# Local attention: the weighing by probabilities in tiles of four heads, with its denominators in another bank

## What was changed

Each `weigh` now takes four heads: eight matmuls by ones into `bank_7`, then eight by the first 32 and eight by the last 32 value columns of each head into the halves of `bank_o`, each head in a 32-column tile. Two weighings are left in a period, one behind each transposed score. A semaphore `den_mm` tells of the denominators; `bank_7` gets new waits before the projection of V, the first pair of norms and the second weighing. `set_oT` handles both halves at once, and the columns of `w_v` and rows of `w_o` are permuted on the host to fit.

```diff
@@ -816,7 +816,9 @@
                 last.then_inc(s_["qk_mm"], 1)
 
             def project_v(s, i, par):
-                if i == 0:
+                if i == 0 and live(s - 2):
+                    pe.wait_ge(s_["logd"], count(s - 2, 2, 1))
+                elif i == 0:
                     pe.wait_ge(s_["normed"], count(s, 4, 3))
                 if i == 1:
                     pe.wait_ge(s_["v"], count(s, 2, 0))
@@ -844,6 +846,8 @@
 
                 if pair == 1:
                     pe.wait_ge(s_["normed"], count(s, 4, 1))
+                elif live(s - 2):
+                    pe.wait_ge(s_["logd"], count(s - 2, 2, 0))
                 elif live(s - 1):
                     pe.wait_ge(s_["v"], count(s - 1, 2, 1))
                 for i in range(2):
@@ -908,23 +912,33 @@
                                             skip_group_check=True)
                 last.then_inc(s_["p_mm"], 1)
 
-            def weigh(s, c, par):
-
-                pe.wait_ge(s_["p"], count(s, 2, c // 2))
-                if c == 0:
-                    pe.wait_ge(s_["v"], count(s, 2, 1))
-                if c > 0 or live(s - 1):
-                    pe.wait_ge(s_["oT"], count(s, 4, c - 1))
-                for den in range(2):
+            def weigh(s, group, par):
+
+                pe.wait_ge(s_["p"], count(s, 2, group))
+                if group == 0:
+                    pe.wait_ge(s_["v"], count(s + 1 if live(s + 1) else s, 2, 1))
+                elif live(s + 2):
+                    pe.wait_ge(s_["normed"], count(s + 2, 4, 3))
+                if group > 0 or live(s - 1):
+                    pe.wait_ge(s_["oT"], count(s, 2, group - 1))
+
+                def head_tiles(dst, lhs, first):
                     for kt in range(2):
-                        for a in range(2):
-                            h = 2 * c + a
-                            src = g["probs"][:, h, 192:320] if kt else g["probs"][:, h, 0:192]
-                            lhs = g["ones"][:] if den else g["v"][par][:, kt, h * DB:(h + 1) * DB]
-                            dst = bank_o[64 * a:64 * a + 64, den * T + (128 if kt else 0):den * T + (256 if kt else 192)]
-                            last = nc.tensor.matmul(dst, lhs, src, start=(kt == 0 and den == 0), stop=(kt == 1),
-                                                    skip_group_check=True)
-                last.then_inc(s_["o_mm"], 1)
+                        for j in range(4):
+                            src = g["probs"][:, 4 * group + j, 192:320] if kt else g["probs"][:, 4 * group + j, 0:192]
+                            last = nc.tensor.matmul(dst[32 * j:32 * j + 32, (128 if kt else 0):(256 if kt else 192)], lhs(kt, j), src,
+                                                    start=(kt == 0 and first), stop=(kt == 1), skip_group_check=True)
+                    return last
+
+                def v_of(half):
+                    def lhs(kt, j):
+                        at = ((2 * group + half) * 4 + j) * 32
+                        return g["v"][par][:, kt, at:at + 32]
+                    return lhs
+
+                head_tiles(bank_7[:, 0:T], lambda kt, j: g["ones"][:], True).then_inc(s_["den_mm"], 1)
+                head_tiles(bank_o[:, 0:T], v_of(0), True)
+                head_tiles(bank_o[:, T:2 * T], v_of(1), False).then_inc(s_["o_mm"], 1)
 
             def transpose_max(s):
                 pe.wait_ge(s_["cut"], count(s, 5, 4))
@@ -939,7 +953,7 @@
                 last.then_inc(s_["mT_mm"], 1)
 
             def project_out(s, i, par):
-                pe.wait_ge(s_["oT"], count(s, 4, 3))
+                pe.wait_ge(s_["oT"], count(s, 2, 1))
                 if i == 1:
                     pass
                 elif live(s + 3):
@@ -960,14 +974,12 @@
                     transpose_max(p - 1)
                 if live(p):
                     repeat_norms(p, 1)
-                if live(p - 2):
-                    weigh(p - 2, 2, par)
                 if live(p + 1):
                     project_qk(p + 1, 2, 1 - par)
                 if live(p - 1):
                     score_t(p - 1, 0, 1 - par)
                 if live(p - 2):
-                    weigh(p - 2, 3, par)
+                    weigh(p - 2, 1, par)
                 if live(p):
                     project_v(p, 0, par)
                 if live(p + 1):
@@ -986,7 +998,6 @@
                     project_qk(p + 2, 0, par)
                 if live(p - 1):
                     score_t(p - 1, 1, 1 - par)
-                    weigh(p - 1, 1, 1 - par)
                 if live(p + 1):
                     repeat_norms(p + 1, 0)
                 if live(p - 2):
@@ -1075,11 +1086,13 @@
                                             bank_7[:, side * T:(side + 1) * T].unsqueeze(1).broadcast_to([128, 2, T]),
                                             ALU.mult).then_inc(s_["normed"], 1)
 
-            def set_oT(s, c, par):
-                dve.wait_ge(s_["invd"], count(s, 4, c))
-                if c == 0 and live(s - 2):
+            def set_oT(s, group, par):
+                dve.wait_ge(s_["invd"], count(s, 2, group))
+                dve.wait_ge(s_["o_mm"], count(s, 2, group))
+                if group == 0 and live(s - 2):
                     dve.wait_ge(s_["out_mm"], count(s - 2, 2, 1))
-                nc.vector.tensor_tensor(g["oT"][par][:, c, :], bank_o[:, 0:T], g["inv_den"][:], ALU.mult).then_inc(s_["oT"], 1)
+                nc.vector.tensor_tensor(g["oT"][par][:, 2 * group:2 * group + 2, :], bank_o[:].rearrange("p (h t) -> p h t", h=2),
+                                        g["inv_den"][:].unsqueeze(1).broadcast_to([128, 2, T]), ALU.mult).then_inc(s_["oT"], 1)
 
             def add_out(s):
 
@@ -1103,14 +1116,12 @@
                     row_max(p, 0, par)
                 if live(p - 1):
                     set_max(p - 1, 1 - par)
-                if live(p - 2):
-                    set_oT(p - 2, 2, par)
                 if live(p):
                     apply_norms(p, 1, par)
                 if live(p + 1):
                     rotate(p + 1, 2)
                 if live(p - 2):
-                    set_oT(p - 2, 3, par)
+                    set_oT(p - 2, 1, par)
                 if live(p - 3):
                     half_stats(p - 3)
                 if live(p + 1):
@@ -1125,8 +1136,6 @@
                     set_oT(p - 1, 0, 1 - par)
                 if live(p + 2):
                     rotate(p + 2, 0)
-                if live(p - 1):
-                    set_oT(p - 1, 1, 1 - par)
                 if live(p + 1):
                     apply_norms(p + 1, 0, 1 - par)
                 if live(p - 2):
@@ -1146,18 +1155,18 @@
             def exp_group(s, group):
                 act.wait_ge(s_["p_mm"], count(s, 2, group))
                 if live(s - 1):
-                    act.wait_ge(s_["o_mm"], count(s - 1, 4, 2 * group + 1))
+                    act.wait_ge(s_["o_mm"], count(s - 1, 2, group))
                 nc.scalar.activation(g["probs"][:, 4 * group:4 * group + 4, :], quad[:, :, 0:320], ACT.Exp).then_inc(s_["p"], 1)
 
-            def invert_den(s, c):
-
-                act.wait_ge(s_["o_mm"], count(s, 4, c))
-                if c > 0 or live(s - 1):
-                    act.wait_ge(s_["invd"], count(s, 4, c - 1))
-                nc.scalar.activation(g["log_den"][:], bank_o[:, T:2 * T], ACT.Ln).then_inc(s_["logd"], 1)
-                act.wait_ge(s_["logd"], count(s, 4, c))
-                if c > 0 or live(s - 1):
-                    act.wait_ge(s_["oT"], count(s, 4, c - 1))
+            def invert_den(s, group):
+
+                act.wait_ge(s_["den_mm"], count(s, 2, group))
+                if group > 0 or live(s - 1):
+                    act.wait_ge(s_["invd"], count(s, 2, group - 1))
+                nc.scalar.activation(g["log_den"][:], bank_7[:, 0:T], ACT.Ln).then_inc(s_["logd"], 1)
+                act.wait_ge(s_["logd"], count(s, 2, group))
+                if group > 0 or live(s - 1):
+                    act.wait_ge(s_["oT"], count(s, 2, group - 1))
                 nc.scalar.activation(g["inv_den"][:], g["log_den"][:], ACT.Exp, scale=-1.0).then_inc(s_["invd"], 1)
 
             def square(s, u):
@@ -1200,20 +1209,18 @@
             def set_v(s, i, par):
                 act.wait_ge(s_["v_mm"], count(s, 2, i))
                 if live(s - 2):
-                    act.wait_ge(s_["o_mm"], count(s - 2, 4, 3))
+                    act.wait_ge(s_["o_mm"], count(s - 2, 2, 1))
                 nc.scalar.activation(g["v"][par][:, i, :], bank_7[:], ACT.Copy).then_inc(s_["v"], 1)
 
             def period(p, par):
                 if live(p + 1):
                     square(p + 1, 1)
-                if live(p - 2):
-                    invert_den(p - 2, 2)
                 if live(p + 1):
                     square(p + 1, 2)
                 if live(p - 1):
                     exp_group(p - 1, 0)
                 if live(p - 2):
-                    invert_den(p - 2, 3)
+                    invert_den(p - 2, 1)
```

(10 more changed lines are left out.)

## The program it belongs to

```python
# dim 128, 8 heads of 64, window 64; q, k, v = split(shift_token(x) @ wqkv)
q = l2norm(q) * qs
k = l2norm(k) * ksc
q, k = rotary_xpos(q, k)
...
bq = q.reshape(b, h, w, WINDOW, d) * QK_SCALE
...
sim = jnp.einsum('bhwid,bhwjd->bhwij', bq, bk)
mask = (i < j) | (i > j + WINDOW) | (j == -1)
sim = jnp.where(mask, -jnp.finfo(sim.dtype).max, sim)
attn = jax.nn.softmax(sim, axis=-1)
out = jnp.einsum('bhwij,bhwjd->bhwid', attn, bv)
...
x = x + o @ wo
```

## The kernel as it stood

| what | value |
|---|---|
| time, median of 3 | 2597.31 us (2595.87 to 2602.07) |
| profiled execution | 2600.35 us, span 2598.7 us |
| TensorE matmuls | 2373.4 us busy, 91% |
| TensorE weight loads | 1847.1 us, 71% |
| VectorE / ScalarE / GpSimd | 63% / 53% / 37% |
| granted TensorE clock, mean | 0.962 |
| TensorE, 1750 to 2100 us | 348.80 of 350 us busy, clock 1.00 |
| `weigh`, V, whole run (L925) | 195.6 us busy in 2048 matmuls |
| `weigh`, ones, whole run (L925) | 182.7 us busy in 2048 matmuls |
| logarithm of denominators (L1157) | 256 times, 385 ns each |
| `oT` (L1082) | 256 times, 424 ns each |

### Its profile

How to read it: one execution, slowest core, us unless ns; L and a number is a source line. 1 busy time by engine, 2 the same in 40 slices (tenths; PEclk the granted TensorE clock), 3 DMA queues, 4 the chain that set the end, 5 groups by cost and what they waited for, 6 DMA issues and landing times. The chain is left out here.

```text
span 2598.7 us, 82086 instructions
## 1 busy us (share of the span) xinstructions
PE 2373.4 (91%) x29440; PEld 1847.1 (71%) x29440; DVE 1638.8 (63%) x3922; ACT 1386.9 (53%) x2865; POOL 964.8 (37%) x1608
## 2 busy tenths in 40 slices
PE   5899999999957999999999969869999999999699
PEld 3566666666635777777777749847777777777599
DVE  3676666766635666666666637656666666666377
ACT  2666666666643445544555538625545555544376
POOL 2454454554423333333333305433333333333055
PEclk8999999999987999999999979969999999999899
DMA  3000000000010000000000001100000000000001
GB/s 102 2 1 0 0 0 0 0 0 0 1 33 1 2 1 0 0 0 0 0 0 0 1 15 31 47 5 2 1 0 0 0 0 0 0 0 1 15 27 38
DMA packets 32033, 21.15 MB, mean 8 GB/s; under 512 B 3604, under 2 KB 30016, under 8 KB 31808
## 3 DMA queue, kind: packets, MB, share of 16 engines
q1 hardware_dynamic: 31936, 19.86, 2.6%
HBM read 10.94 MB, written 8.39 MB: 7 GB/s over the span
## 5 line engine op out<-in xcount | busy, mean ns | idle before, releaser
L757 POOL TENSOR_TENSOR b_unit<-b_rot_c,b_rot_s 128x256 f32<-128x256 f32 x512 | 363.3, 731 | 742.5 <-DVE b_rot_s L1058 538.1
L555 DVE TENSOR_REDUCE a_row_max<-quad 128x2 f32<-128x256 f32 (+1 forms) x512 | 260.8, 551 | 142.2 <-PE quad L446 142.1
L276 POOL TENSOR_SCALAR_AFFINE_SELECT a_probs<-a_probs 128x256 f32<-128x256 f32 x512 | 199.0, 407 | 322.0 <-ACT a_probs L649 321.8
L1157 ACT ACTIVATE b_log_den<-bank 128x256 f32<-128x256 f32 x256 | 98.6, 385 | 392.0 <-PE bank L925 390.8
L1057 DVE TENSOR_TENSOR b_rot_c<-bank,b_tab_c 128x512 f32<-128x512 f32 x256 | 176.4, 689 | 197.1 <-ACT b_sq_all L1169 197.1
L1082 DVE TENSOR_TENSOR b_oT<-bank,b_inv_den 128x256 f32<-128x256 f32 x256 | 108.7, 424 | 262.1 <-ACT b_inv_den L1161 262.1
L649 ACT ACTIVATE a_probs<-quad 128x768 f32<-128x768 f32 x256 | 206.6, 807 | 103.7 <-PE quad L422 99.5
L1169 ACT ACTIVATE b_sq_all<-bank 128x512 f32<-128x512 f32 x256 | 152.0, 594 | 197.7 <-PE bank L815 189.6
L1021 DVE TENSOR_REDUCE b_row_max<-quad 128x4 f32<-128x512 f32 (+1 forms) x256 | 198.7, 818 | 84.0 <-PE quad L877 84.0
L1150 ACT ACTIVATE b_probs<-quad 128x1280 f32<-128x1280 f32 x128 | 158.5, 1238 | 128.5 <-PE quad L907 128.4
L925 PE MATMUL bank<-b_probs,b_v 128*64 128x192 f32 (+1 forms) x2048 | 195.6, 312 | 5.7 <-DVE b_oT L1082 5.7
(11 more groups left out here) (181 smaller groups left out, 6437.6 us busy)
## 6 DMA issues: line engine op xcount, KB each, us to landing
out<-c_res SPq DMA_DIRECT2D x64, 128.0 KB, 1.8
xa<-L_attn_x_dram SPq DMA_DIRECT2D x32, 128.0 KB, 2.1
a_sel_raw<-a_sel_dram SPq DMA_DIRECT2D x1, 1024.0 KB, 7.1
b_sq_all<-b_w_qk_dram SPq DMA_DIRECT2D x2, 512.0 KB, 3.6
c_w<-c_w_dram SPq DMA_DIRECT2D x2, 342.0 KB, 3.0
b_rope<-b_rope_dram SPq DMA_DIRECT2D x1, 512.0 KB, 3.6
b_sq_all<-b_w_v_dram SPq DMA_DIRECT2D x2, 256.0 KB, 3.9
b_w_o<-b_w_o_dram SPq DMA_DIRECT2D x2, 256.0 KB, 3.6
```

Source lines behind the costliest of these rows:

```text
L276: nc.gpsimd.affine_select(out=diag, in_=diag, pattern=[[0, 2], [1, 128]], compare_op=ALU.is_ge, fill=0.0, base=0, channel_multiplier=-1).t ...
L555: nc.vector.tensor_reduce(row_maxs[par][:, i, h:h + 2], pair_s[:, :, cols], AX.X, ALU.max).then_inc(max_set, 1)
L757: nc.gpsimd.tensor_tensor(g["unit"][u][:, half, :], g["rot_c"][u % 2][:, half, :], g["rot_s"][u % 2][:, 1 - half, :], ALU.add).then_inc(s_ ...
```

## Expected

TensorE was taken to bound the window stage: 1.36 us less a period, minus waits of 0.4 and 0.1 us, leaves 0.85 to 0.95 us, about 57 us over 64 periods. Forecast 2540 us, range 2508 to 2572 us.

## Timing with the edit

The kernel now needs 3.5% less time.

The changed kernel takes 2507.03 us (median of 4, 2503.21 to 2509.18) against 2596.59 us before in the same comparison: 89.6 us less, a ratio of 0.965 with a 95% interval of 0.9631 to 0.967. It is faster, and by more than the forecast range (2508 to 2572 us) allowed.

A forecast was written before the change was run, and what follows sets the result against it.

The forecast's parts named there:

- both new waits: TensorE's transposed score waiting for the copied maximum, 0.4 us with the semaphore; V's projection waiting for the denominators' logarithm, 0.1 us.
- TensorE bounds the stage: Window stage: TensorE busy 348.8 of 350 us; 64 periods of 22.44 us, so 1 us in each is worth 64.
- Two weighings of four heads at 37.5 ns a matmul: TensorE, each period: two weighings of 48 matmuls, 1.8 us each, replace four of 1.24 us; 1.36 us less.
- The rival, 62 ns for each matmul whatever its width: Weighing on TensorE: 2.98 us instead of 2.48, with both waits about 2693 us; chance of any slower result 0.04.
- A weighing costs what lies between its start and the next start: TensorE before the change: a two-head weighing runs from 1909.44 to 1910.68, 1.24 us; four are 4.96 us a period.
- The copied maximum comes 0.4 us late: Before the transposed score: 0.92 us of slack loses a 1.24 us weighing, opening a 0.32 us wait, 0.4 with semaphore.
- The logarithm of the denominators holds the projection of V by 0.1 us: ScalarE's logarithm, behind a 1.24 us exponential, ends some 1.75 us after the scores, when the new weighing does; 0.1 us wait.

## Looking back

### Why the prediction fell short

The kernel was forecast at 2540 us, 57 us faster; it came to 2507.03 us, 89.6 us faster. The direction and both new waits were right, the size was not. The main cause of the gain is that the denominators of four heads go through TensorE, the bound of this stage, in one pass of four 32-column tiles instead of two passes of two 64-column tiles: with the new order (two weighings of four heads in a period, not four of two) but 64-column tiles the kernel took 2585.41 us. The kernel before took 2599.1 us beside it, so the order brings 13.7 us and the tiles the other 78.4 us. The forecast fell short because it put the handovers around a weighing, 0.49 us a period, at nothing.

- **TensorE bounds the stage, and a microsecond of its chain in a period is worth 64.** Right: a period fell from 22.44 to 21.12 us, and 64 x 1.32 = 84.5 us. The other 5 us were not traced to a step.
- **Two weighings of four heads at 37.5 ns a matmul, 3.6 us a period instead of 4.96.** Right within 0.05 a period: the two take 1.75 and on average 1.80 us, a gain of 1.41 us. In the same order, what 32-column tiles save is all in the denominators of four heads (0.54 to 0.57 us instead of 1.14). V takes the same 1.2 us in either form, with twice the instructions in the narrow one: the time goes with the columns that pass through tiles side by side, not with the number of matmuls. The rival, 62 ns for each matmul whatever its width, is out; V in 64-column tiles, a third fewer matmuls in the weighing, made the kernel slower, 2523.73 us.
- **A weighing costs what lies between its start and the next start, 1.24 us.** This is the step that failed. What stands next to a weighing also holds the engine longer than it does without one (call this the handover), and the start-to-start reading books that to the neighbour. The transposed score holds TensorE 2.10 us before a weighing and 1.90 before the norms; the repeated norms take 0.65 and 0.56 us; the projection behind a weighing 0.90 and, with the wait taken away, 0.81; the sum of squares, which has 32-column tiles itself, 1.00 before a 64-column weighing and 0.89 before a 32-column one. Together 0.49 us a period, 31 us in all, that the forecast didn't have. The first three, 0.38 us, come with taking two weighings out: the score and the norms are as short in the kernel with the new order and the old tiles. The last, 0.11 us, comes with the narrower tiles.
- **What the handover is.** For the part between 32 and 64 columns it is the change of tile shape. With 64-column tiles put back the sum of squares took 1.00 us again, and with V alone in 64-column tiles the weight load stood idle for 0.20 us between denominators and V, where nothing is waited for, and the kernel lost 16.7 us. The Trainium skill, page TensorEngine Tiling (Array Packing), section Key Properties, says that a change of tiling mode, not merely of tile, drains TensorE. The trace agrees, at about 0.1 us of start-to-start time for each change between 32 and 64 columns. The other parts are measured but their cause is not shown: how much of the 0.20 us behind the transposed score is a change of tile shape and how much the semaphore was not separated, and the projection's 0.09 us isn't explained by the shape alone, since it takes 0.88 us behind the output projection, whose tiles have the projection's own shape.
- **The copied maximum comes 0.4 us late.** Right in kind, too small: 0.58 us in the mean. A slack of 0.92 us less a weighing really worth about 1.42 leaves 0.50 and not 0.32; the same missed handover, and 0.08 us for the semaphore as forecast. With the row maxima of the first four heads taken over half the columns the wait went, the period fell by 0.60 us and the kernel took 2467.78 us; the same edit in the kernel before left its period at 22.44 us, so without the wait VectorE's work doesn't set the pace of the steady periods.
- **The logarithm of the denominators holds the projection of V by 0.1 us.** Nearly nothing: the weighing ahead of it takes 1.77 to 1.82 us instead of 1.75.

The account of a period: -1.41 for the weighings, -0.49 for the handovers, +0.58 for the maximum, together -1.32, which is what was measured. The little that the logarithm costs is inside the first number. The forecast had -1.36, 0 and +0.5, the last for both waits. The first and the last nearly cancel in what they missed (0.05 us more gained, 0.08 more lost); the handovers are the miss.

### What to carry to other kernels

When work is taken out of a saturated TensorE, read what its removal is worth as the distance from the start of what stands ahead of it to the start of what follows, less what that neighbour takes elsewhere without it; the start-to-start time of the work itself leaves its entry out. Put matmuls of one tile shape next to each other: a change between 32 and 64 columns cost 0.11 us here. A matmul by ones that only replicates a sum gained from the narrower tile here, while V, whose columns are all needed, gained nothing. And work that stood between a reduction and the instruction that reads its result was also its cover: subtract what it covered from what its removal gives.

### What was not expected of the hardware

A change between 32-column and 64-column tiles cost 0.11 to 0.12 us on TensorE even without a semaphore (0.66 instead of 0.54 us for the same 16 matmuls). A period after holds 2048 / 64 = 32 more matmuls in the trace than before and yet is 1.32 us shorter. VectorE's maximum over every second column of four banks took 0.88 us for 2 reductions instead of 1.56, so its time falls with the elements read, even with a stride of two, though by a little less than half.
